# Moving the small work of two cross attentions from VectorE to GpSimd and ScalarE, and cutting the first layer norm of the second one in three

**Trace summary.** The page is one execution under the profiler, slowest core; times in us unless marked ns, Lnnn a source line. Parts: engine busy times, 40 slices in busy tenths (PEclk is TensorE's granted clock), DMA queues, the critical chain, the costliest instruction groups (busy, mean ns, idle before and its releaser), DMA issues. The chain is left out here.

```text
span 1383.9 us, 20663 instructions
## 1 busy us (share of the span) xinstructions
PE 1112.4 (80%) x6684; PEld 814.9 (59%) x6684; DVE 996.0 (72%) x2652; ACT 656.6 (47%) x1498; POOL 656.6 (47%) x812
## 2 busy tenths in 40 slices
PE   3783479999999779999945776745888768899997
PEld 3561256777777567888833443533454456788886
DVE  3547746676767569999866674366788569999987
ACT  1334646666666343444443444234566554344543
POOL 1211026677777678666633223541121178466664
PEclk9886779999999979999967998957999968899999
DMA  5170000000000001111115330016552021111112
GB/s 149 35 241 0 5 28 1 1 1 2 1 1 1 1 8 54 49 51 46 46 33 178 108 87 1 1 34 143 127 127 51 2 61 61 42 31 43 39 36 64
DMA packets 51118, 68.93 MB, mean 50 GB/s; under 512 B 9107, under 2 KB 33504, under 8 KB 50199
## 3 DMA queue, kind: packets, MB, share of 16 engines
q1 hardware_dynamic: 49671, 67.36, 17.0%
q10 hardware_dynamic: 1344, 0.30, 0.1%
HBM read 53.17 MB, written 14.17 MB: 49 GB/s over the span
## 5 line engine op out<-in xcount | busy, mean ns | idle before, releaser
L1268 POOL CAST e_h_high<-e_h 128x512 fp32r<-128x512 f32 x288 | 258.2, 926 | 134.3 <-ACT e_h L1439 131.5
L1334 DVE TENSOR_TENSOR e_h_low<-e_h,e_h_high 128x512 fp32r<-128x512 f32 x288 | 253.2, 936 | 21.8 <-POOL e_h_high L1268 13.5
L1439 ACT ACTIVATE e_h<-bank,w_L_b 128x512 f32<-128x512 f32 x160 | 108.6, 690 | 117.7 <-PE bank L1463 117.6
L2114 ACT ACTIVATE L_prob<-bank 128x512 f32<-128x512 f32 x192 | 111.1, 601 | 87.5 <-PE bank L2248 70.8
L2026 DVE TENSOR_REDUCE L_nmax<-bank 128x2 f32<-128x512 f32 x192 | 125.0, 679 | 35.3 <-PE bank L2232 35.3
L1061 ACT ACTIVATE ca_prob<-ca_sm,ca_mx 128x128 f32<-128x128 f32 (+1 forms) x256 | 113.6, 448 | 59.7 <-DVE ca_mx L974 59.6
L912 POOL TENSOR_SCALAR ca_prob<-ca_prob,ca_rden 128x128 f32<-128x128 f32 x128 | 78.0, 610 | 101.1 <-DVE ca_rden L984 101.1
L1439 ACT ACTIVATE e_h<-bank 128x512 f32<-128x512 f32 x128 | 76.4, 599 | 100.3 <-PE bank L1463 93.0
L1461 PE MATMUL bank<-e_x_high,e_first_high 128*128 128x512 f32 x288 | 116.9, 406 | 2.6 <-ACT e_h L1439 2.6
L913 POOL TENSOR_SCALAR ca_prob<-ca_prob,ca_rden 128x256 f32<-128x256 f32 x128 | 118.9, 929 | 0.0
L1462 PE MATMUL bank<-e_x_low,e_first_high 128*128 128x512 f32 x288 | 116.1, 403 | 0.0
(11 more groups left out here) (363 smaller groups left out, 2403.9 us busy)
## 6 DMA issues: line engine op xcount, KB each, us to landing
e_gate_row<-e_gate_rows SPq DMA_DIRECT2D x64, 256.0 KB, 3.1
L_rows_of_pairs<-L_parts SPq DMA_DIRECT2D x96, 128.0 KB, 1.9
L_qs<-L_rows_of_pairs SPq DMA_DIRECT2D x16, 384.0 KB, 5.0
L_ks<-L_rows_of_pairs SPq DMA_DIRECT2D x16, 384.0 KB, 6.5
e_raw<-in_L_W SPq DMA_DIRECT2D x20, 256.0 KB, 3.1
e_raw<-in_L_up_w SPq DMA_DIRECT2D x8, 256.0 KB, 6.4
e_raw<-in_L_down_w SPq DMA_DIRECT2D x8, 256.0 KB, 6.3
L_ctxT<-in_ctxT SPq DMA_DIRECT2D x2, 768.0 KB, 5.2
```

Of the source, the lines that this page charges most:

```text
L1268: nc.gpsimd.tensor_copy(h_high[n % 2][:, c, :], h[n % 2][:, c, :]).then_inc(high_r, 1)
L1334: nc.vector.tensor_tensor(h_low[n % 2][:, c, :], h[n % 2][:, c, :], as_f32(h_high[n % 2][:, c, :]), ALU.subtract).then_inc(low_r, 1)
L1439: nc.scalar.activation(h[n % 2][:, c, :], k.bank[UPS[(4 * n + c) % NU]][:], act_fn, bias=w["L3_b1"][:, u:u + 1] if bias else 0.0).then_inc ...
```

**Timings so far.**

| what | before |
|---|---|
| median of 3 runs (lowest to highest) | 1383.72 us (1383.22 to 1383.97) |
| the profiled execution's own time | 1385.68 us |
| its span in the profile | 1383.9 us |
| mean granted clock of PE, share of full speed | 0.903 |
| busy: PE, DVE, ACT, POOL | 1112.4, 996.0, 656.6, 656.6 us |
| first and last maximum of the layer 2 and 3 attentions (L2026) | from 741.0 us to 1088.5 us, 192 in all |
| last split part of maxima (L1968) | 32 in all |

**Computes.**

```python
q = heads(x_or_norm(x) @ wq + bq);  k = heads(ctx @ wk + bk);  v = heads(ctx @ wv + bv)
a = softmax(q @ k.T / sqrt(d))      # per head, 256 x 256; layer 3 also masks the keys
x = x + (a @ v joined over heads) @ wo + bo
```

**Patch.** On POOL: the splitting of the maxima and the normalisation for the next stage, both from DVE; its older work (value tiles, output bias, the two subtractions of query and key parts) is put at fixed heads of each step. On ACT: the query bias and the copy of the turned maxima, both from DVE. The first norm of layer 3 is taken over tiles 0 to 3, 4 to 7 and 8 to 15 in place of 0 to 3 and 4 to 15, and its pieces are put between other DVE work. The keys of the first two batches get PSUM banks of their own, and ACT's splits move to other heads.

```diff
+    PASS, FIRST_KEYS = (3, 4, 5, 6), (2, B_MISC)
...
+    HIGH, MIDDLE, LAST_PART = (HB + 3, 1, 3) if H > 8 else (HB + 2, 1, 2)
...
-    groups_of = [slice(0, T), slice(T, NT)]
+    groups_of = [slice(0, T), slice(T, 2 * T), slice(2 * T, NT)]
...
+                def new_parts(b, half):
+                    c, src = b % 2, nmax[b % 2][:, half * 2 * HB:(half + 1) * 2 * HB]
+                    pool.wait_ge(mx_r, b * H + (half + 1) * HB)
+                    if 2 * b + half >= 1:
+                        pool.wait_ge(nt_ps, 2 * b + half)
+                    order.mark(pool.tensor_copy(nparts[c][:, 0, :], src))
+                    order.settle()
+                    order.mark(pool.tensor_tensor(nrest[c][:], src, nparts[c][:, 0, :], ALU.subtract))
+                    order.settle()
+                    order.mark(pool.tensor_copy(nparts[c][:, 1, :], nrest[c][:]))
+                    order.settle()
+                    pool.tensor_tensor(nparts[c][:, 2, :], nrest[c][:], nparts[c][:, 1, :], ALU.subtract).then_inc(np_r, 1)
+
+                def next_normalised(b):
+                    pool.wait_ge(nrs, n1 + b + 1)
+                    scale = nboth if masked else nrstd
+                    for t in range(b * T2, (b + 1) * T2):
+                        pool.tensor_scalar(next_xn[:, t, :], stream[:, t, :], ntwo[:, t, 0:1], scale[:, t:t + 1], ALU.subtract, ALU.mult)
...
+                for s in range(B + 2):
+                    for h in range(H):
+                        if h == 0 and 1 <= s <= B:
+                            new_parts(s - 1, 1)
+                        if s < B and h == (HB if s == 0 else 1):
+                            value_tiles(s)
+                            with_bias(s)
+                        if h == LAST_PART:
+                            for b in PREPARED.get(s - 1, {}):
+                                last_part(b)
+                        if s < B and h == HB - 1:
+                            new_parts(s, 0)
+                        if h == HB + 1 and 0 <= s - 3 < B:
+                            next_rstd(s - 3)
+                            next_normalised(s - 3)
+                        if h == H - 1:
+                            for b in PREPARED.get(s, {}):
+                                split(b)
+                next_rstd(B - 1)
+                next_normalised(B - 1)
...
-                def queries(b):
-                    bank = k.bank[BS[b] if b < 2 else B_MISC]
-                    v.wait_ge(proj_ps, 2 * b + (2 if b < 2 else 1))
+                def keys(b):
+                    bank = k.bank[FIRST_KEYS[b] if b < 2 else B_MISC][:, 0:L]
+                    v.wait_ge(proj_ps, b + 3 if b < 2 else 2 * b + 2)
                     if b >= 2:
                         low_is_here(v, b - 2)
-                    ts(qk[b % 2][:, 0:L], bank[:, 0:L], bq[:, 0:1], None, ALU.add).then_inc(qk_r, 1)
...
-                def new_parts(b, half):
-                    c, src = b % 2, nmax[b % 2][:, half * 2 * HB:(half + 1) * 2 * HB]
-                    v.wait_ge(mx_r, b * H + (half + 1) * HB)
-                    order.mark(cp(nparts[c][:, 0, :], src))
-                    order.settle()
-                    order.mark(tt(nrest[c][:], src, nparts[c][:, 0, :], ALU.subtract))
-                    order.settle()
-                    order.mark(cp(nparts[c][:, 1, :], nrest[c][:]))
-                    order.settle()
-                    tt(nparts[c][:, 2, :], nrest[c][:], nparts[c][:, 1, :], ALU.subtract).then_inc(np_r, 1)
-
-                def maxima_rows(b, half):
-                    v.wait_ge(nt_ps, b * 2 + half + 1)
-                    cp(nT[half][b % 2][:], k.bank[B_MISC][:].bitcast(BF16)[0:6 * HB, 0:P]).then_inc(nt_r, 1)
...
-                def next_normalised(b):
-                    v.wait_ge(nrs, n1 + b + 1)
-                    normalise(nc, next_xn, stream, ntwo, nboth if masked else nrstd, range(b * T2, (b + 1) * T2))
...
+                def first_stats(j):
+                    ln_stats(k, order, stream[:, groups_of[j], :], six[:, groups_of[j], :], two[:, groups_of[j], :], lambda ins: ins.then_inc(stats, 1))
+
                 if norm:
-                    for t in groups_of:
-                        ln_stats(k, order, stream[:, t, :], six[:, t, :], two[:, t, :], lambda ins: ins.then_inc(stats, 1))
-                    normalised(range(0, T))
+                    first_stats(0)
                 if masked:
                     mask_parts()
+                if norm:
+                    normalised(range(0, T))
                 for b in range(2):
-                    queries(b)
                     keys(b)
+                if norm:
+                    first_stats(1)
                 for b in range(2):
                     first_rests(b)
                 for b in range(2):
                     first_lows(b)
                 if norm:
-                    normalised(range(T, NT))
+                    normalised(range(T, 2 * T))
+                    first_stats(2)
+                    normalised(range(2 * T, NT))
...
-                        if 0 <= e < B and h == SECOND_HALF:
-                            maxima_rows(e, 1)
                         if s < B:
                             v.wait_ge(s_ps, s * H + h + 1)
+                            if s >= 2 and h % HB == 0:
+                                v.wait_ge(np_r, 2 * (s - 2) + h // HB + 1)
...
-                            if h == HB - 1:
-                                new_parts(s, 0)
-                            if h == FIRST_HALF:
-                                maxima_rows(s, 0)
...
-                        if h == HB and 0 <= s - 4 < B:
-                            next_normalised(s - 4)
-                    if s < B:
-                        new_parts(s, 1)
                 next_stats(B - 1)
-                next_normalised(B - 2)
-                next_normalised(B - 1)
...
+                def queries(b):
+                    bank = k.bank[BS[b] if b < 2 else B_MISC]
+                    act.wait_ge(proj_ps, b + 1 if b < 2 else 2 * b + 1)
+                    if b >= 2:
+                        low_is_here(act, b - 2)
+                    nc.scalar.activation(qk[b % 2][:, 0:L], bank[:, 0:L], ACT.Identity, bias=bq[:, 0:1]).then_inc(q_r, 1)
+
+                def maxima_rows(b, half):
+                    act.wait_ge(nt_ps, b * 2 + half + 1)
+                    nc.scalar.copy(nT[half][b % 2][:], k.bank[B_MISC][:].bitcast(BF16)[0:6 * HB, 0:P]).then_inc(nt_r, 1)
...
+                            maxima_rows(e, 1)
                             maxima(e, 1)
                         if s < B and h == min(FIRST_HALF + 2, H - 1):
+                            maxima_rows(s, 0)
...
+                        if (s, h) in PROJECTED and PROJECTED[s, h][0] == "q":
+                            queries(PROJECTED[s, h][1])
+                        if h == MIDDLE:
                             for b in PREPARED.get(s - 1, {}):
                                 middle(b)
-                        if h == H - 1:
+                        if h == HIGH:
```

More of the change, by code:

```diff
@@ L1741, in stage_cross_attention @@
     BS, BE, BV, B_OUT, B_MISC = (0, 1, 2), (3, 4), 5, 6, 7
-    PASS = (3, 4, 5, 6)
+    PASS, FIRST_KEYS = (3, 4, 5, 6), (2, B_MISC)
     OUT, STEP = 4, H // 4
@@ L1777, in stage_cross_attention @@
         out32, rden, o, oT = sb("out32", [P, G, L], c=2), sb("rden", [P, H])[0], sb("o", [P, T2, P])[0], sb("oT", [P, L])[0]
-        stats, rs, n0 = k.norms(2 if norm else 0)
+        stats, rs, n0 = k.norms(3 if norm else 0)
         nstats, nrs, n1 = k.norms(B)
@@ L1786, in stage_cross_attention @@
         stacked, stacked_b, nrow = each("stacked", RING), each("stacked_b", RING), [each("nrow_a", 2), each("nrow_b", 2)]
-        xn_r, xT_ps, xT_r, proj_ps, qk_r = (sem(n) for n in ("xn", "xT_ps", "xT", "proj_ps", "qk"))
+        xn_r, xT_ps, xT_r, proj_ps, q_r, k_r = (sem(n) for n in ("xn", "xT_ps", "xT", "proj_ps", "q", "k"))
         part_r, rest_r, biased, mask_r = each("part", 3), sem("rest"), sem("biased"), sem("mask") if masked else None
@@ L1874, in split, with last_part @@
                     pool.wait_ge(part_r[0], b + 1)
-                    pool.wait_ge(qk_r, 2 * b + 2)
                     nc.gpsimd.tensor_tensor(pair(rest[at]), pair(qk[at]), p[:, 0, :, b % 2, :], ALU.subtract).then_inc(rest_r, 1)
+                def last_part(b):
+                    p, at = parts[b // 2 % 2], b % 2
                     pool.wait_ge(part_r[1], b + 1)
@@ L1893, in next_rstd, with value_tiles @@
                         rstd_on_pool(k, order, ntwo[:, of(b), 1], nrstd[:, of(b)], T2).then_inc(nrs, 1)
[L1895 to L1900, removed]
+                def new_parts(b, half):
[15 more added lines that the diff above has]
+                        pool.tensor_scalar(next_xn[:, t, :], stream[:, t, :], ntwo[:, t, 0:1], scale[:, t:t + 1], ALU.subtract, ALU.mult)
+                def value_tiles(b):
                     pool.wait_ge(v_r, b // 2 + 1)
@@ L1905, in _, with with_bias @@
```

(84 more changed lines are left out.)

**Predicted.** PE and DVE were taken to hold each other up in both stages. From 1383.7 us, minus 5 (layer 3), 3 (layer 2) and 0.5 (norm), plus 1.2 (last tiles), it came to about 1376.5 us, range 1365 to 1387.

**Outcome.** Change in run time: +1.6%.

| what | before | after |
|---|---|---|
| median of 4 runs (lowest to highest) | 1383.47 us (1383.04 to 1383.97) | 1406.53 us (1401.78 to 1408.80) |
| ratio to before, 95% interval | | 1.0162 (1.0136 to 1.0189) |
| the profiled execution's own time | 1385.68 us | 1401.78 us |
| its span | 1383.9 us | 1400.0 us |
| busy: PE, DVE, ACT, POOL | 1112.4, 996.0, 656.6, 656.6 us | 1113.1, 955.7, 667.2, 707.5 us |

The change made the kernel slower by 1.6%. The profiled execution is the fastest of the four, so its span shows some 16 us of a median loss of 23.

What follows compares the result with a forecast made beforehand.

Steps and rivals of the forecast that it cites:

- Only what PE waits for comes back: Both stages: of some 20 us DVE work saved in each, only 5 us (layer 3) and 3 us (layer 2) were counted.
- the sum: Whole kernel: 1383.7 - 5 - 3 - 0.5 + 1.2, about 1376.5 us.
- The step that failed first: Each batch: two small copies counted within the DVE work removed, near 3 us of a batch's 17 us in layer 3.
- The strongest way to the other side: Maxima's path gets longer: 0.7 us for each of 16 second halves, about 1395 us; slower given chance 0.21.
- The other part of that sentence: Maxima's path: small POOL instructions take about 0.19 us but in order behind splits and normalisations; within the 0.7 us.
- The second failed step: Three-piece norm: first normalisation about 1 us earlier, second statistics ahead of the first split; gain of 0.5 us.
- The last tiles' normalisation on GpSimd: End of each stage: two tiles at about 0.61 us on POOL against 0.34 on DVE; plus 0.6 us twice.

**Why the prediction was wrong.**

The forecast was a gain to 1376.5 us, with 1365 to 1387 us as the range; the change took 1406.53 us, 1.62% (1.36 to 1.89) more than before. The main cause is the copy of the turned maxima on ScalarE, directly ahead of the two DMA issues that wait for it: with this copy alone put back on VectorE the kernel took 1387.70 us (ratio 1.0026), so it cost 18.8 us. The first norm in three pieces cost 10.7 us by the same reckoning. With both undone 27 us came back, and what else was changed won 4.6 us, which leaves the loss of some 22 us. Percentages below are of the time before; 1% is 13.8 us.

Point by point:

- *"Only what PE waits for comes back", with 5 us for layer 3 and 3 us for layer 2 from less work on VectorE.* This held in direction. With the copy on VectorE and the norm in two pieces, but the splitting and next normalisation on GpSimd and the query bias on ScalarE, the kernel took 1377.68 us, 0.33% (0.13 to 0.54) faster than before. That is 4.6 us, where the sum had 8 us, less 1.2 us for the last tiles. Its profile, of one of the faster executions, was 4.5 us shorter in layer 2 and 3.8 us shorter in layer 3. Which of the three moves brings this, or the new PSUM banks of the first keys and the new places of ScalarE's splits, was not separated.
- *The step that failed first: the two small copies were counted only as work that VectorE loses.* They were placed on an engine whose queue also issues the DMAs behind them. An issue takes 0.73 us of that queue. Before, the copy on VectorE was done 0.2 us ahead of them and most of the issuing ran under ScalarE's work; 0.69 us stayed open in a late first half. With the copy right in front, 1.57 us stayed open at nearly every half batch of layer 2. At a first half an exponential stood behind, and PE's product with the values behind that: PE waited 2.38 us where it had waited 1.35. In the second half the copy came behind an exponential too, and PE waited 1.79 us for the DMA where it had waited 0.64. A late step of layer 2 went from 10.9 to 13.3 us. In that step PE waited 1.2 us more in all; the rest is that it ran slower behind the longer wait, at a granted clock of 0.54 for 3.7 us, where it had stayed at 1.00. Added alone to the kernel before, the copy cost 0.90% (12.5 us); kept on ScalarE but moved one head ahead of the issues, it cost only 0.25% more than on VectorE, a difference within the intervals.
- *The strongest way to the other side named the copy between exponentials, at 0.7 us for each second half, 1395 us.* The place was right, the mechanism was not: the path's length was counted, but not the issue time that nothing covered any more, and only half of the half batches; the fall of the granted clock was not counted either. The copy alone, added to the kernel before, gave 1396.98 us, near that 1395 us by luck: all of it was lost in layer 2 and none in layer 3, where in the kernel before ScalarE already stood still for 1.90 and 1.41 us around the issues of one batch. The other part of that sentence, the splitting on GpSimd, did not happen: the waits of PE's loads for the split maxima in layer 2 fell from 4.3 to 2.2 us.
- *The second failed step: the three-piece norm as a gain of 0.5 us.* It cost 10.7 us (0.77% by undoing it alone, 0.59% with the copy back on VectorE). The first normalisation did start 1.4 us earlier, but the sum followed only this first piece to the first split. It left out what the third piece delays: the last turned tiles came 5 us later, behind them on ScalarE two clears of 3.6 us each, and behind those the query bias that the same change had put there and that PE needed before the keys of batch 4 (5.95 us of waiting). Moving only the clears to where ScalarE was idle took the wait away and shortened layer 3 by 9.4 us in the profile.
- *The last tiles' normalisation on GpSimd, plus 0.6 us for each stage.* A tile took 0.795 us and not the 0.61 us of another line; by these rows the two tiles take 0.9 us more than on VectorE, an estimate; no run isolates it.

What stays open: the runs of the changed kernel spread from 1401.78 to 1408.80 us, where the four of before beside them lay within 1 us; in the two other series before spread over 7.0 and 9.6 us. The four of the changed kernel stand in the order of their mean granted clocks, 0.903 for the fastest and 0.898 for the slowest. In the profiles, kernels with the copy directly ahead of the issues took 134.1 to 140.3 us in layer 2, the longest two at the lowest granted clock (0.82); that the clock makes the whole spread was not tested.

**What to carry to other kernels.**

A small instruction that moves to an engine is paid for by what stands around it in that engine's order: ask what waits behind it, and whether that engine also issues the DMAs that need its result. If it does, put another instruction of some length between the two, as one head's distance here won back 1.11% of the 1.36% that the copy had cost. And when a chain at the head of a stage is cut in pieces to start earlier, follow the last piece as far as the first, down to the work that other engines have queued behind it.

**What the runs showed of the hardware.**

- DVE's normalisation of a 128x128 tile, 0.33 to 0.34 us otherwise, took 2.18 and 1.99 us for the two tiles that ran while POOL's memsets ran (950.4 to 952.6 us, in the profile after); the next one, after they had ended, took 0.33 us again. The Trainium skill, GPSIMD Engine Reference, section "Specifications", says that GpSimd shares its SBUF interfaces with VectorE, with contention for VectorE instructions in a 2-port mode or with two inputs from SBUF; these two durations are in keeping with that, and no run here shows which of the two it was. With ScalarE's clears moved, the two tiles beside the memsets took 2.19 and 1.99 us again. In the kernel before, the same memsets lay at 931 to 933 us, where DVE waited.
- A DMA of ScalarE from SBUF to SBUF took 0.73 us of its queue to issue (median of 64, before and after), 3 times the 0.25 us of the copy that fed it.
- In a late step of layer 2 of the changed kernel PE was busy throughout (824.0 to 827.5 us) at a granted clock of 1.00, then waited 2.38 us, and in the 3.7 us behind (829.92 to 833.63 us) the granted clock was 0.54, most of it at the lower of the two levels (1.2 GHz). Pairs of score matmuls took 0.61 us there in place of 0.38. In the kernel before, with waits of 1.35 us at this place, the clock stayed at 1.00 (822.25 to 844 us). Over the late steps of layer 2 it was 0.97 before (794 to 847 us), 0.90 in the changed kernel (800 to 853 us) and 1.00 with both parts undone (789 to 841 us). In the step with the fall PE's waits were 1.20 us longer and the step 2.57 us.
